# Two perceiver layers with 32 experts: the first tile's loads and score banks, the experts' pieces, and six fillings

**Profile.** How to read it: one execution, slowest core, us unless ns; L and a number is a source line. 1 busy time by engine, 2 the same in 40 slices (tenths; PEclk the granted TensorE clock), 3 DMA queues, 4 the chain that set the end, 5 groups by cost and what they waited for, 6 DMA issues and landing times.

```text
span 2993.7 us, 60215 instructions
## 1 busy us (share of the span) xinstructions
PE 2842.6 (95%) x23625; PEld 2303.9 (77%) x23625; DVE 1974.0 (66%) x5687; ACT 1819.6 (61%) x4740; POOL 564.8 (19%) x620
## 2 busy tenths in 40 slices
PE   6899999999999999999999999999999999987872
PEld 4778888888888888888888888888888888864562
DVE  3346667676666766767666676676766667666584
ACT  3466666666676666666667666666666666654241
POOL 0001111111111111111111111111111111112373
PEclk9999999999999999999999999999999999999996
DMA  7301211111001111111100111111110011000398
GB/s 247 98 20 66 71 44 44 41 39 35 26 19 40 39 38 38 38 38 38 33 20 22 37 37 37 37 37 37 37 33 16 26 36 37 21 21 26 85 179 225
DMA packets 150059, 153.99 MB, mean 51 GB/s; under 512 B 34169, under 2 KB 143927, under 8 KB 148976
## 3 DMA queue, kind: packets, MB, share of 16 engines
q1 hardware_dynamic: 133264, 133.37, 14.2%
q0 software_dynamic: 15360, 12.57, 2.7%
q10 hardware_dynamic: 1152, 4.19, 0.3%
HBM read 129.14 MB, written 49.91 MB: 60 GB/s over the span
## 4 chain that ended last, share of the span: by engine, by line
PE 87%; DMA 4%; DVE 3%; SPq 2%; issue 2%; POOL 2%; ACT 1%; POOLq 0%; DVEq 0%
PE psS L679 25%; PE psW L679 19%; PE psC L679 12%; PE psB L679 9%; PE psD L679 9%; PE psW L762 4%; PE psD L943 4%; DMA out_odd<-wv,wkT 1%; PE psC L823 1%; PE psB L823 1%; PE psB L696 1%; SPq L578 1%; PE psC L696 1%; DMA cxT<-out_odd 1%; DMA out_x<-wv,wq 1%
## 5 line engine op out<-in xcount | busy, mean ns | idle before, releaser
L679 PE MATMUL psS<-cxT,qk 128*128 128x256 f32 x2048 | 493.0, 384 | 1.8 <-ACT prA L1092 1.8
L679 PE MATMUL psW<-prTA,cx 128*128 128x256 f32 x2048 | 491.7, 383 | 0.7 <-ACT prTA L1064 0.7
L679 PEld LDWEIGHTS psW<-prTA,cx 128*128 128x128 f32 x2048 | 377.6, 190 | 62.9 <-issue 16.6
L679 PEld LDWEIGHTS psS<-cxT,qk 128*128 128x128 f32 x2048 | 370.5, 191 | 48.0 <-ACT prA L1092 2.2
L1445 DVE TENSOR_REDUCE smA<-psS 128x2 f32<-128x512 f32 x256 | 177.1, 692 | 319.9 <-PE psS L679 317.0
L1292 POOL TENSOR_TENSOR stB<-stB,neg_half 128x1 f32<-128x1 f32 x128 | 70.8, 553 | 1596.3 <-DVE stB L1415 1296.4
L1092 ACT ACTIVATE prA<-psS,smA 128x256 f32<-128x256 f32 x512 | 238.0, 470 | 194.2 <-DVE smA L1445 184.7
L1195 ACT ACTIVATE prD<-prD,smD 128x256 f32<-128x256 f32 x504 | 249.6, 498 | 26.2 <-DVE smD L1633 26.2
L1099 ACT ACTIVATE prA<-prA,smA 128x256 f32<-128x256 f32 x512 | 231.0, 502 | 11.0 <-DVE smA L1450 8.1
L1633 DVE CUSTOM_DVE_ANT_0 prD<-psD,mask_add 128x256 f32<-128x256 f32 x504 | 185.3, 420 | 62.2 <-issue 62.2
L1064 ACT ACTIVATE prTA<-psW 128x512 f32<-128x512 f32 x258 | 153.3, 594 | 96.5 <-PE psW L762 88.8
(11 more groups left out here) (287 smaller groups left out, 6021.5 us busy)
## 6 DMA issues: line engine op xcount, KB each, us to landing
cx<-in_ctx SPq DMA_DIRECT2D x32, 512.0 KB
cxT<-in_ctxT SPq DMA_DIRECT2D x64, 256.0 KB
cxD<-in_ctx SPq DMA_DIRECT2D x32, 512.0 KB, 4.0
cxTD<-in_ctxT SPq DMA_DIRECT2D x64, 256.0 KB, 4.5
expert_in<-in_c_empty_rows SPq DMA_DIRECT2D x32, 289.0 KB, 8.2
mask<-in_mask SPq DMA_DIRECT2D x64, 128.0 KB, 2.7
cx<-in_L_ffn_W SPq DMA_DIRECT2D x96, 64.0 KB, 3.5
wq<-expert_in SPq DMA_DIRECT2D x17, 289.0 KB, 3.9
```

Source lines behind the costliest of these rows:

```text
L679: return pe.matmul(out, lhsT, rhs, start=first, stop=last, **kw)
```

**Starting point.**

| what | value |
|---|---|
| time, median of 3 runs | 2991.1 us (2989.41 to 2994.05) |
| profiled execution: its time, its span | 2995.41 us, 2993.7 us |
| TensorE matmuls busy | 2842.6 us (95%) |
| VectorE, ScalarE, GpSimd busy | 1974.0, 1819.6, 564.8 us |
| granted TensorE clock over the span | 0.987 |
| chain that ended last | PE 87%, DMA 4%, DVE 3%, SPq 2%, issue 2%, POOL 2% |
| DMA packets | 150059, 153.99 MB; under 512 B 34169 |

**Reference program.**

```python
# x: 64 samples x 64 tokens x 256; ctx: 64 x 256 x 256; mask: keys valid per sample
x = x + xattn0(layernorm(x), ctx, Wq, Wk, Wv, Wo)           # 16 heads of 64
x = x + rope_attention(layernorm(x), wq, wk, wv, wo, ...)   # 16 heads of 16
x = x + bit_ffn(layernorm(x))                               # weights to -1, 0, 1, activations to 8 bits
x = x + xattn1(ctx, ctx, layernorm(x), mask, Wv, Wk, Wq, Wo, bo)  # one 16 x 16 weight for all heads
x = x + alibi_attention(layernorm(x), ...)
x = x + experts(layernorm(x))                               # 32 experts, top 4, plus a shared one

def weight_quant(w):                   # w1: 1024 x 256, w2: 256 x 1024
    scale = 1.0 / clip(mean(abs(w)), 1e-5, None)
    return clip(round(w * scale), -1, 1) / scale

# experts: row e of xe holds the tokens sent to e, C = 256 places
h = silu(einsum('ecd,edi->eci', xe, W1)) * einsum('ecd,edi->eci', xe, W3)
ye = einsum('eci,eid->ecd', h, W2)     # W1, W3: 32 x 256 x 128 bf16, W2: 32 x 128 x 256 bf16
out = sum over the 4 choices of gate * ye[expert, place]
```

**Patch.**

- The first tile (only that one) alternates its scores between psS and a bank of psB, and its unit u waits for the exponential of u - 2.
- The raw feed-forward weights are loaded as four halves into prD, prTD, prB and prTC, after the first operands and the context instead of ahead of them. Their sums, scales and quantisation are spread over VectorE's score units of the first tile; TensorE forms the means after unit 3.
- The diagonal blocks come from the host as one array of 128 x 3 x 128, in one load among the constants, without the memset.
- TensorE starts with 64 matmuls of 128 x 128 bf16 on ones.
- An expert's three weights lie together in memory: one load of 1536 bytes per partition instead of three loads with 256- and 512-byte pieces. Its rows are read two neighbours per partition (2312 bytes) instead of one and one (1156 bytes).
- Six fillings are longer: 9 to 16, 16 to 22, 12 to 16, 10 to 13, 16 to 19 and 13 to 22 matmuls of 512 columns, 32 more in all.

```diff
@@ -158,15 +158,15 @@
     1:b_tr 2:d_s.1 0:a_z.2 1:b_av 0:a_tr.3 0:a_s.5 1:b_aot 2:d_tr.2 0:a_z.3 1:b_wo 2:d_tr.3 0:a_tr.4 0:a_s.6
     0:a_z.4 2:d_av.1 3:c_tr 0:a_tr.5 2:d_s.2 3:c_av 0:a_s.7 3:c_aot 0:a_z.5 2:d_tr.4 3:c_wo 1:f_xt 2:d_tr.5
     0:a_tr.6 1:f_up 2:d_av.2 0:a_z.6 2:d_s.3 3:m_xt 0:a_tr.7 0:a_v.0 0:a_z.7 3:m_gu 0:a_v.1 0:a_y 2:d_tr.6
-    2:d_tr.7 2:d_av.3 1:f_ht 2:d_r 1:f_down 3:m_out 2:d_o 0:warm.7 0:b_xt 0:b_qkv 0:warm.9 1:d_xt 2:c_xt 1:d_g
+    2:d_tr.7 2:d_av.3 1:f_ht 2:d_r 1:f_down 3:m_out 2:d_o 0:warm.7 0:b_xt 0:b_qkv 0:warm.16 1:d_xt 2:c_xt 1:d_g
     2:c_qkv 1:d_s.0 0:b_qkt 0:warm.5 0:b_s 1:d_tr.0 2:c_s 1:d_tr.1 1:d_av.0 0:b_tr 1:d_s.1 0:b_av 1:d_tr.2
     0:b_aot 0:b_wo 1:d_tr.3 0:warm.4 2:c_tr 1:d_av.1 1:d_s.2 2:c_av 1:d_tr.4 2:c_aot 1:d_tr.5 2:c_wo 1:d_av.2
-    1:d_s.3 2:m_xt 2:m_gu 0:f_xt 0:f_up 0:warm.16 2:m_out 1:d_tr.6 1:d_tr.7 1:d_av.3 1:d_r 0:warm.4 1:d_o
+    1:d_s.3 2:m_xt 2:m_gu 0:f_xt 0:f_up 0:warm.22 2:m_out 1:d_tr.6 1:d_tr.7 1:d_av.3 1:d_r 0:warm.4 1:d_o
     0:warm.7 0:f_ht 0:warm.3 1:c_xt 0:f_down 1:c_qkv 0:warm.3 0:d_xt 0:d_g 1:c_s 0:d_s.0 0:d_s.1 0:warm.4
     0:d_tr.0 0:d_tr.1 0:warm.4 1:c_tr 0:d_av.0 1:c_av 0:d_s.2 0:d_tr.2 1:c_aot 0:d_tr.3 1:c_wo 0:d_av.1 0:d_s.3
-    0:d_tr.4 1:m_xt 1:m_gu 0:d_tr.5 0:d_av.2 0:warm.4 0:d_tr.6 0:warm.12 1:m_out 0:d_tr.7 0:d_av.3 0:d_r
-    0:warm.4 0:d_o 0:warm.10 0:c_xt 0:c_qkv 0:warm.8 0:c_s 0:warm.16 0:c_tr 0:warm.2 0:c_av 0:warm.4 0:c_aot
-    0:c_wo 0:warm.9 0:m_xt 0:m_gu 0:warm.13 0:m_out 0:warm.45
+    0:d_tr.4 1:m_xt 1:m_gu 0:d_tr.5 0:d_av.2 0:warm.4 0:d_tr.6 0:warm.16 1:m_out 0:d_tr.7 0:d_av.3 0:d_r
+    0:warm.4 0:d_o 0:warm.13 0:c_xt 0:c_qkv 0:warm.8 0:c_s 0:warm.19 0:c_tr 0:warm.2 0:c_av 0:warm.4 0:c_aot
+    0:c_wo 0:warm.9 0:m_xt 0:m_gu 0:warm.22 0:m_out 0:warm.45
 """)
 
 SCALAR_ORDER = listed("""
@@ -343,10 +343,7 @@
         once.append((sw13_bf[:, :, EI:2 * EI], chunked(a["L1_ffn_sw3T"])))
         sw2_bf = const_for_setup([D], a["L1_ffn_sw2T"], BF16)
 
-        diag = setup.cut(3, P)
-        diag_loads = [(diag[HD * h:HD * h + HD, n, HD * h:HD * h + HD], a["L1_xattn_W" + k])
-                      for n, k in enumerate("qkv") for h in range(P // HD)]
-
+        diag = const_for_setup([3, P], a["L1_xattn_Wqkv"])
 
         identb = sb("identb", [P, P], BF16)
         beforeb = sb("beforeb", [P, P], BF16)
...
@@ -376,10 +373,6 @@
         prA = sb("prA", [P, 2, 2, CTX])
         smA = sb("smA", [P, 2, 3, 2])
 
-        up_raw = raw[:, 0:DC * FF].rearrange("p (c n) -> p c n", c=DC)
-        down_raw = raw[:, DC * FF:2 * DC * FF].rearrange("p (c n) -> p c n", n=D)
-        raw_loads.append((up_raw, chunked(a["L0_ffn_w1T"])))
-        raw_loads.append((down_raw, chunked(a["L0_ffn_w2T"])))
 
         xb = sb("xb", [P, 2, D])
         xnB, xnTB = sb("xnB", [P, D]), sb("xnTB", [P, DC, P])
@@ -442,7 +435,14 @@
         part = sb("part", [P, 2, D])
 
 
-        s_once, s_diag, s_zero = sem("s_once"), sem("s_diag"), sem("s_zero")
+        up_raw = [prD[:].rearrange("p u k n -> p (u k n)"), prTD[:].rearrange("p u s k n -> p (u s k n)")]
+        down_raw = [prB[:].rearrange("p g c n -> p (g c n)"), prTC[:].rearrange("p g c n -> p (g c n)")]
+        for half in range(2):
+            raw_loads.append((up_raw[half], a["L0_ffn_w1T"][half * P:(half + 1) * P, :]))
+            raw_loads.append((down_raw[half].rearrange("p (c n) -> p c n", n=D),
+                              chunked(a["L0_ffn_w2T"][half * (FF // 2):(half + 1) * (FF // 2), :])))
+
+        s_once, s_zero = sem("s_once"), sem("s_zero")
         s_first, s_raw = sem("s_first"), sem("s_raw")
         s_tables = sem("s_tables")
         s_setup_dve, s_setup_act = sem("s_setup_dve"), sem("s_setup_act")
...
@@ -486,6 +488,10 @@
         heads_low, heads_high = Signal(sem("heads_low"), 1), Signal(sem("heads_high"), 1)
         tail = Chain(sem("tail"), ["y_ps", "x1"])
         scores_ps = Signal(sem("scores_ps"), UNITS)
+
+        def scores_bank(t, u):
+
+            return psB[:, 0, :] if t.c == 0 and u % 2 else psS[:]
         neg_max = Signal(sem("neg_max"), UNITS)
         exp_done = Signal(sem("exp_done"), UNITS)
         inv_sum = Signal(sem("inv_sum"), UNITS)
@@ -569,17 +575,13 @@
                                  ).then_inc(in_cx[p], 16)
 
             load_x(Tile(0))
-            for dst, src in raw_loads:
-                sp.dma_start(dst, src).then_inc(s_raw, 16)
             for dst, src in first:
                 sp.dma_start(dst, src).then_inc(s_first, 16)
             load_context(Tile(0))
+            for dst, src in raw_loads:
+                sp.dma_start(dst, src).then_inc(s_raw, 16)
             for dst, src in once:
                 sp.dma_start(dst, src).then_inc(s_once, 16)
-            sp.wait_ge(s_setup_pool, 2)
-            for dst, src in diag_loads:
-                sp.dma_start(dst, src).then_inc(s_diag, 16)
-
 
             sp.dma_start(a["out"][TILES * P:, :], a["c_zero_rows"]).then_inc(s_tables, 16)
 
@@ -613,11 +615,7 @@
                 p = e.par
                 if e.back(2).exists:
                     sp.wait_ge(ex_weights.sem, ex_weights.at(e.back(2), 0))
-                sp.dma_start(ex_w13[:, p, :, 0:EI], a["L1_ffn_W1"][bass.ts(e.c, D), :].rearrange("(c p) n -> p c n", p=P)
-                             ).then_inc(ex_w_in[p], 16)
-                sp.dma_start(ex_w13[:, p, :, EI:], a["L1_ffn_W3"][bass.ts(e.c, D), :].rearrange("(c p) n -> p c n", p=P)
-                             ).then_inc(ex_w_in[p], 16)
-                sp.dma_start(ex_w2[:, p], a["L1_ffn_W2"][bass.ts(e.c, EI), :]).then_inc(ex_w_in[p], 16)
+                sp.dma_start(ex_w[:, p, :], a["expert_weights"][bass.ts(e.c, P), :]).then_inc(ex_w_in[p], 16)
 
             def traffic(t):
                 if t.exists and 1 <= t.c < TILES:
@@ -649,7 +647,7 @@
                 if e.back(ROW_BUFFERS).exists:
                     old = e.back(ROW_BUFFERS)
                     sp.wait_ge(ex_added[old.c % ADDERS], added(old))
-                sp.dma_start(ex_x[n], expert_in[bass.ts(e.c, CAP), :].rearrange("(k p) d -> p k d", p=P)
+                sp.dma_start(ex_x[n], expert_in[bass.ts(e.c, CAP), :].rearrange("(p k) d -> p k d", p=P)
                              ).then_inc(ex_in[n], 16)
 
             load_rows(Tile(0))
@@ -678,13 +676,19 @@
             def mm(out, lhsT, rhs, first, last, **kw):
                 return pe.matmul(out, lhsT, rhs, start=first, stop=last, **kw)
 
-            pe.wait_ge(s_setup_pool, 8)
-            pe.wait_ge(s_setup_dve, 2)
-            mm(psD[:, 0, 0:2], ones[:], wsum[:], True, True).then_inc(s_setup_pe, 1)
+            pe.wait_ge(s_setup_pool, 7)
+            for _ in range(64):
+                mm(psB[:, 0, 0:P], onesb[:], onesb[:], True, True)
+
+            def weight_means():
+                pe.wait_ge(s_setup_dve, 4)
+                for half in range(2):
+                    ins = mm(psD[:, 0, 0:2], ones[:], wsum[:, half, :], half == 0, half == 1)
+                ins.then_inc(s_setup_pe, 1)
 
             def late():
                 pe.wait_ge(s_once, 16 * len(once))
-                pe.wait_ge(s_diag, 16 * len(diag_loads))
+                pe.wait_ge(s_setup_dve, 5)
                 mm(psD[:, 1, 0:P], diag[:, 0, :], diag[:, 1, :], True, True).then_inc(s_setup_pe, 1)
                 for c in range(DC):
                     ins = mm(psD[:, 0, c * D:(c + 1) * D], diag[:, 2, :], woT_x[:, c, :], True, True)
@@ -742,14 +746,16 @@
                 if u == 4:
                     pe.wait_ge(mapped_even.sem, mapped_even.at(t, 3))
                     pe.wait_ge(mapped_odd.sem, mapped_odd.at(t, 3))
-                if u >= 1:
-                    pe.wait_ge(exp_done.sem, exp_done.at(t, u - 1))
+                if u >= 2 or (u and t.c):
+                    pe.wait_ge(exp_done.sem, exp_done.at(t, u - 1 if t.c else u - 2))
                 for k in range(2):
                     j = 2 * quarter + k
                     for c in range(DC):
-                        ins = mm(psS[:, k * CTX:(k + 1) * CTX], qk[:, c, b, 2 * j:2 * j + 2, :],
+                        ins = mm(scores_bank(t, u)[:, k * CTX:(k + 1) * CTX], qk[:, c, b, 2 * j:2 * j + 2, :],
                                  cxT[:, t.par, c, b, :], c == 0, c == DC - 1)
                 ins.then_inc(scores_ps.sem, 1)
+                if t.c == 0 and u == 3:
+                    weight_means()
 
             def a_tr(t, u):
                 pe.wait_ge(probs.sem, probs.at(t, u))
...
@@ -1080,8 +1086,6 @@
                                scale=DH ** -0.5).then_inc(front.sem, 1)
 
             def a_qp(t, c, g):
-                if t.c == 0 and (c, g) == (0, 0):
-                    act.wait_ge(s_setup_dve, 11)
                 act.wait_ge(mapped_ps.sem, mapped_ps.at(t, 2 * g + c))
                 copy(qk[:, c, :, 8 * g:8 * g + 8:2, :].rearrange("p b h s -> p h b s"),
                      mapped_banks[c][0].rearrange("p (h b s) -> p h b s", h=4, b=2)).then_inc(mapped_even.sem, 1)
...
@@ -1374,26 +1377,30 @@
```

(66 more changed lines are left out.)

**Forecast.** TensorE was taken to bound nearly all middle tiles, untouched by the change, which acts on the first 80 us, last tiles and experts. Sum: 2991 - 9 - 2 - 9 - 2 = 2969 us, range 2955 to 2982.

**After the run.** New time over old: 0.9956, so close to no change.

The changed kernel took 2978.99 us (median of 6 runs, 2977.24 to 2980.69) against 2993.0 us of the kernel before (6 runs, 2989.41 to 2994.88): a ratio of 0.9956, 95% interval 0.9944 to 0.9968. On 2993.0 us that ratio is about 13 us less (the medians themselves differ by 14.0 us).

What follows compares the result with a forecast made beforehand.

Steps and rivals of the forecast that it cites:

- the wait for the small loads: Start, before the folded weights: with 24 small loads made one, they can form at about 43 us, 9 us less.
- the second score bank: First tile, three units at 4.86 us each: with two banks 4.1 us, TensorE's own work, 2 us less.
- the experts' pieces: Experts' scatter-add chain: a tenth of the DMA load gone, 0.3 us per expert over 32 experts, about 9 us less.
- the fillings: Last tiles: 32 more matmuls, mostly in waits; keeping 2.4 GHz gives back 3 us, overlong fillings take 1: 2 us less.
- the move: Start: raw weights behind the first operands bring first scores forward, helping only up to the gate; no separate gain counted.
- Both sides of the forecast: Fillings: 3 us gained by keeping 2.4 GHz against 1 us lost to overlong fillings; at worst all 7 us on the path.

**Why the direction was right and most of the terms were not.**

The prediction forecast 22 us less, 2969 us: 9 us from the wait for the small loads, 2 us from the second score bank, 9 us from the experts' pieces, 2 us from the fillings. Measured were 14 us less by the medians and 13 us by the ratio, 2978.99 us, inside the range of 2955 to 2982 us near its upper end. The start gave about what the first two terms add up to, though not for their reasons. Of the other two, the fillings gave nothing that can be told from zero and the pieces between nothing and about 5 us, not 9.

**The main cause is the load of the diagonal blocks, together with the earlier first operands.** Before, SyncE issued 24 loads of 1 KB one after another from 40.24 to 51.32 us, 0.46 us each, and TensorE could not form the folded weights before the last had landed at 52.45 us. The kernel before with these loads made one took 2985.48 us, a ratio of 0.9982 (5.4 us less). The whole change with only these 24 loads put back took 2990.07 us, 0.9993 (0.9983 to 1.0002), as good as nothing. The whole change had 0.9956. So the parts do not add up: by the ratios 5.4 and 2.1 us apart, 13 together. The times alone show this only at the edge of their intervals; the traces show why it is so. The rest of the start's changes bring TensorE earlier to the gate, its wait for the small loads, and with the 24 loads it then stood idle for 10.32 us there instead of 2.99. The one load for the diagonal blocks and the raw weights moved behind the first operands, with no other part of the change, gave 0.9971, 8.7 us of the 13. The two rows of the kernel before on which this rests, the last eight of the small loads and TensorE behind them:

```profile
47.66 3.66 SPq L581 DMA_DIRECT2D area_c<-in_L_xattn_Wv  x8
...
52.59 2.19 PE L679 MATMUL psD<-area_c 128*128 128x128 f32 x6 [2.99 <-DMA area_c<-in_L_xattn_Wv]
```

**The gate was placed rightly, and its size was wrong.** The prediction had the folded weights wait for the last small load, and took 9 us for the end of this wait, the difference between 52.5 us and an estimated landing at 43. But a gate is worth only as much as the engine behind it waits, and TensorE arrived at 49.6 us: 2.99 us idle, and 1.9 us more for the next two groups of matmuls, which ran at 1.2 GHz after the pause (2.19 and 2.56 us instead of 1.09 and 1.74). Alone it measured 5.4 us. The rest of the start's gain, 3.3 us by the ratios (8.7 less 5.4) and 3.9 us by the profiles at the last tile's x (9.3 less 5.4), came with the raw weights' new place. The first operands, with 2 MB of raw weights no longer ahead of them, let the first matmuls begin at 10.12 us instead of 15.15. And VectorE no longer rounds the raw weights ahead of the first scores: before, its copy of the projected queries began at 22.61 us, behind that rounding, where ScalarE's copy of the other half had begun at 21.34 us. No run separates the two. The prediction said that the move helps only up to the gate, and put it at nothing. But once the gate was open, nothing was left to swallow an earlier arrival. In the profile of the changed kernel TensorE came to the folded weights 2.8 us earlier (46.82 us against 49.6), less than the 4.8 us by which the first scores were earlier (22.60 against 27.38 us). Two sums of the raw weights, 4.5 us in all, now stand in the chain between the first units; they were not tried elsewhere. In the three other kernels with the changed start, one of them with one score bank, TensorE was there at 43.2 to 43.6 us, 6.0 to 6.4 us earlier than before, with a better granted clock ahead of it. For the whole start the sum was still near: 11 us predicted (9 and 2), 9.3 us between the two profiles at the last tile's x (2648.9 and 2639.6 us), where nothing in between had taken it back, and 10.9 and 11.2 us in two other kernels with the changed start (2638.0 and 2637.7 us). That is luck: a gate priced 3.6 us too high and a bank that gave next to nothing made up for a gain that had been put at nothing.

**The second score bank gave next to nothing, where 2 us were predicted.** The first tile's later units took 4.86 us with one bank and with two; in the units before them the second bank saved about 0.5 us. The prediction had taken the bank for what held the scores back. By the chain and the listed orders it is the order of the instructions (no run changed it): TensorE has a transpose ahead of the next scores, that transpose needs the bank psW, psW is emptied by a copy on ScalarE, and that copy stands behind the exponential of the unit just made. With the bank alone undone the kernel took 2979.57 us (0.9964, 0.9949 to 0.9979) against 2978.99 us (0.9956).

**The experts' pieces gave 0 to 5 us, where 9 were predicted.** The prediction took a tenth of the DMA load as gone and 0.3 us per expert off the landings of the scatter-adds. Step by step: from 2860 to 2920 us the loads' packets fell from 13458 to 4187, but their share of the DMA engines only from 46.4% to 40.7%, so it was 6% of the load (5.7 of 95 points) and not a tenth. Over the whole stretch of the scatter-adds that share was 40.9 to 43.3% in four profiles with the old pieces and 36.1 to 37.0% in four with the new. And the scatter-adds' landings hardly followed: the one of their four kinds that had taken 5.5 us took 5.0, while in the kernel with the new pieces alone the four kinds took from 4.2 to 5.5 us. Over the whole stretch even that kind had 5.0 us before, not 5.5, and 4.7 us after. The issue of the scatter-adds on GpSimd, 1.54 us each and two per expert, did not change at all. With the pieces alone the kernel took 2990.73 us, 0.9992 (0.9983 to 1.0001). The changed kernel with the old pieces took 2981.95 us, 0.9973 (0.9963 to 0.9982), against 0.9956 (0.9944 to 0.9968). The stretch of the scatter-adds averaged 126.6 us with the old pieces and 125.0 us with the new in four profiles each. A part of the error was to take one profile's landing as a fixed price: the profile of before had the longest stretch of all eight. Why less load on the DMA engines did not shorten the landings stays open.

The Trainium skill, "DMA: Bandwidth & Descriptors", section Bandwidth, says that transfers under 64 KB are dominated by descriptors. The trace does not show the descriptors' part of the 24 loads of 1 KB; what they cost here was their issue one behind the other in one queue, 0.46 us each and 11.1 us in all, more than the 1.54 us of the last landing. The same page, section Anatomy of one DMA, puts a fixed cost of about 2 us on one transfer on GpSimd's path; the scatter-adds' landings of 4 to 5.5 us lie above that.

**The fillings gave nothing that can be told from zero, where 2 us were predicted.** From the last tile's x to the first scatter-add, the profiles with the old fillings took 171.5, 171.4, 172.9 and 172.7 us, those with the new 172.1, 170.4, 174.7 and 171.7 us. The granted clock over this stretch was 0.95 to 0.98 in the four old and in the four new. Both sides of the forecast show in the rows. The two stretches at a clock of 0.83 stayed at 0.83, the next fell from 1.00 to 0.66, and there the twelve matmuls ahead of the first filling of 22 took 2.67 us in the chain, where the same twelve had taken 1.54 before; the filling itself added a piece of 5.66 us, where the 16 matmuls of before stood beside the chain. Later, one group of 32 matmuls in the chain (about 2759 us in the changed kernel) took 3.10 us in all four profiles with the new fillings, but 4.7 us in three of the four with the old, where the granted clock had fallen to between 0.87 and 0.96. No run took the fillings alone.

**What stays open.** The one load for the diagonal blocks and the moved raw weights gave 8.7 us by the ratio, the whole 13. The experts' pieces may hold 2.4 of the other 4.5 us. The rest lies within the intervals, and neither the 64 matmuls at the start nor the fillings were run alone in a timed kernel.

**What to carry to other kernels.**

Before pricing the removal of a wait, find when the waiting engine arrives: the wait's own idle time, and what runs slower behind it, is its price, not the distance from the release to the new release. Two changes, one that opens a gate and one that brings the engine to it earlier, have to be counted together: here either alone gave a part, and both gave more than the sum. And a second buffer helps only if no instruction ahead of the next producer, in program order, depends on the consumer.

**What the runs showed of the hardware that was not expected.**

The opening matmuls did warm TensorE, but not each time. Without them (the kernel with only the one load for the diagonal blocks and the moved raw weights) the first 16 matmuls into psS took 3.42 us in the timeline and the next 16 into psW 1.95, and these were done at 16.3 us. With them, three profiles (the changed kernel with the old pieces, with the 24 loads, and with one score bank) have 2.05 and 1.80 us in the chain and an end at 14.7 to 14.9 us; the granted clock is 1.00 from 10 to 16 us. But the profiled execution of the changed kernel has 3.78 and 2.66 us, an end at 17.7 us and a clock of 0.50 in the same stretch. The burst ends at 7.6 us, 2.5 us before the weights have landed, and whether 2.4 GHz is still granted at 10 us differs from one execution to the next. So against this one profile without it the burst was worth 1.4 to 1.6 us in three profiles and cost 1.4 us in the fourth. Where the small loads were one load, the first tile's x came between 76.4 and 80.0 us. The Trainium skill, "TensorE: Matmul & The Clock Gate", Part 1, says that the point at which the clock changes varies from run to run of one kernel; these profiles agree.

A row's clock of 1.00 while TensorE is idle or just begins says little: without the burst the rows from 10 to 14 us have 1.00, and the matmuls in them took nearly twice as long as with it (11 in 2 us against 20). The row without the burst, and the one of the changed kernel with the old pieces:

```profile
12.00:14.00 2.00, 2.00 (x11) 2.00 (x11) 0.00 (x0) 0.00 (x0) 0.00 (x0) 1.00 1.04 385
12.00:14.00 2.00, 2.00 (x20) 2.00 (x19) 0.00 (x0) 0.00 (x0) 0.00 (x0) 1.00 1.03 379
```

Medians of the same kernel before were 2991.1 us (three runs), 2993.0 us (these and three more), and 2990.1 and 2991.93 us on two other occasions, and its single runs spread from 2985.17 to 2996.56 us. A term of 2 us is smaller than that, and a landmark in one profile moved by up to 3.6 us with nothing changed ahead of it.
